# Second product of eight experts: W2 held in the array and slots streamed, with rows turned back one expert later

### What is the reference?

```python
C = int(CAP_FACTOR * S / E)                # 320 slots for each of 8 experts
...
xin = x_pad[idx]                           # (8, 320, 256)
h = jax.nn.relu(jnp.einsum('ecd,edh->ech', xin, w1) + b1[:, None, :])   # 1024 hidden
out = jnp.einsum('ech,ehd->ecd', h, w2) + b2[:, None, :]
...
final = jnp.zeros((S + 1, d), xf.dtype).at[idx.reshape(-1)].add(out.reshape(-1, d))[:S]
```

### What was edited?

The second product now holds 128x128 blocks of W2 and streams the 320 slots, for two blocks of output features, with the hidden blocks in the outer loop. Features therefore come out along the partitions: VectorE adds the bias as one value per partition into `yT_sb`, TensorE turns it back into rows in `turn_rows` (in the next expert, after its fourth hidden block; for the last expert at the end), and ScalarE copies the rows to `y_sb` in `rows_out`, behind the sixth, seventh and eighth activation. The turned rows use banks 4 and 5, which the slots also use. The second parts of W2 move from GpSimd to VectorE. The store of an expert's rows is issued in the next expert. b2 comes in with the other rows that are turned into columns, and its broadcast over the partitions goes. The loops over experts are written out. The declarations are left out here.

```diff
@@ -360,7 +361,7 @@
 
             def store_rows(e, j):
                 rows_e = experts_dram[bass.ds(e * CAP, CAP), :]
-                sp.wait_ge(y_ready, MT * e + MT)
+                sp.wait_ge(row_ready, MT * e + MT)
                 sp.dma_start(rows_e[0:(MT - 1) * P, :].rearrange("(m p) d -> p m d", p=P),
                              y_sb[:, j, 0:MT - 1, :]).then_inc(y_out[j], 16)
                 sp.dma_start(rows_e[(MT - 1) * P:CAP, :], y_sb[0:MTAIL, j, MT - 1, :]).then_inc(y_out[j], 16)
@@ -383,18 +384,17 @@
             def expert(e, j, slots=True, w1_too=True, w2_too=True):
                 if w2_too:
                     next_w2(e + 1)
+                if e >= 1:
+                    store_rows(e - 1, 1 - j)
                 if w1_too:
                     next_w1(e + 2)
                 if slots:
                     sp.wait_ge(xin_turned, DC * e + DC)
                     load_slots(e + 2, j)
-                store_rows(e, j)
-
-            with sp.Fori(0, E // 2 - 1) as k:
-                for j in range(2):
-                    expert(2 * k + j, j)
-            expert(E - 2, 0, slots=False, w1_too=False)
-            expert(E - 1, 1, slots=False, w1_too=False, w2_too=False)
+
+            for e in range(E):
+                expert(e, e % 2, slots=e + 2 < E, w1_too=e + 2 < E, w2_too=e + 1 < E)
+            store_rows(E - 1, (E - 1) % 2)
 
             ov = out.rearrange("t p d -> p t d")
             for g in range(NG - 1):
@@ -486,17 +486,6 @@
                     norm2(i - 3)
                 if 7 <= i < NB + 7:
                     scatter(i - 7)
-
-
-            def split_w2(e):
-                for k in range(2):
-                    pool.wait_ge(w2_hi_ready, 2 * e + (k + 1))
-                    half = slice(k * H2, (k + 1) * H2)
-                    pool.tensor_tensor(w2_lo[:, half, :], w2_raw[:, half, :], w2_hi[:, half, :].bitcast(F32),
-                                       ALU.subtract).then_inc(w2_lo_ready, 1)
-
-            with pool.Fori(0, E) as e:
-                split_w2(e)
 
 
             pool.wait_ge(gath_zeroed, 1)
@@ -747,7 +736,7 @@
                     if isinstance(e, int) and e == 0:
                         act.wait_ge(logits_done, NB)
                     else:
-                        act.wait_ge(y_done, MT * e)
+                        act.wait_ge(y_done, DC * e)
                 half = slice(k * H2, (k + 1) * H2)
                 nc.scalar.copy(w2_hi[:, half, :], w2_raw[:, half, :]).then_inc(w2_hi_ready, 1)
 
@@ -764,6 +753,17 @@
                         nc.scalar.copy(h_hi[:, f, :], h_ring[:, f % 4, :]).then_inc(h_hi_act, 1)
                     if f == 1:
                         w2_first(e, 1)
+                    if f >= FC - MT and e >= 1:
+                        rows_out(e - 1, f - (FC - MT))
+
+            def rows_out(e, m):
+                if m == 0:
+                    act.wait_ge(y_turned, e + 1)
+                    if e >= 2:
+                        act.wait_ge(y_out[e % 2], 32 * (e // 2))
+                n = P if m < MT - 1 else MTAIL
+                at = m % 2 * D
+                nc.scalar.copy(y_sb[0:n, e % 2, m, :], bank[4 + m // 2][0:n, at:at + D]).then_inc(row_ready, 1)
 
             def expert(e, j, follows=True):
                 w2_first(e, 0)
@@ -773,13 +773,10 @@
                     w1_first(e + 1)
 
             slots_hi(0)
-            expert(0, 0)
-            expert(1, 1)
-            with act.Fori(1, E // 2 - 1) as k:
-                for j in range(2):
-                    expert(2 * k + j, j)
-            expert(E - 2, 0)
-            expert(E - 1, 1, follows=False)
+            for e in range(E):
+                expert(e, e % 2, follows=e + 1 < E)
+            for m in range(MT):
+                rows_out(E - 1, m)
 
 
             def split_h(q, g, source):
@@ -1253,6 +1250,12 @@
                     vec.tensor_tensor(xT_lo[:, c, :], bank[4 + c][:, 0:CAP], xT_hi[:, c, :].bitcast(F32),
                                       ALU.subtract).then_inc(xT_lo_ready, 1)
 
+            def w2_second(e, k):
+                dve.wait_ge(w2_hi_ready, 2 * e + (k + 1))
+                half = slice(k * H2, (k + 1) * H2)
+                vec.tensor_tensor(w2_lo[:, half, :], w2_raw[:, half, :], w2_hi[:, half, :].bitcast(F32),
+                                  ALU.subtract).then_inc(w2_lo_ready, 1)
+
             VEC_HI = [f for f in range(FC) if f % 4 != 3]
 
             def hidden(e):
@@ -1271,35 +1274,30 @@
                         vec.tensor_copy(h_hi[:, f, :], h_ring[:, f % 4, :]).then_inc(h_hi_dve, 1)
                     if f >= 1:
                         second(f - 1)
+                    if f in (2, 4):
+                        w2_second(e, f // 2 - 1)
                 second(FC - 1)
 
-            def result(e, j, m):
-                n = P if m < MT - 1 else MTAIL
-                dve.wait_ge(y_done, MT * e + (m + 1))
-                bb = b2_row[0:n, bass.ds(e, 1), :].rearrange("p a d -> p (a d)")
-                vec.tensor_tensor(y_sb[0:n, j, m, :], bank[6 + (MT * j + m) % 2][0:n, 0:D], bb, ALU.add).then_inc(y_ready, 1)
-
-            def expert(e, j, first=False, follows=True):
+            def result(e, c):
+                dve.wait_ge(y_done, DC * e + (c + 1))
+                if e >= 1:
+                    dve.wait_ge(y_turned, e)
+                at = B2 + DC * e + c
+                vec.tensor_scalar(yT_sb[:, c, :], bank[6 + c][:, 0:CAP], cols[:, at:at + 1], None,
+                                  ALU.add).then_inc(yT_ready, 1)
+
+            def expert(e, j, follows=True):
                 hidden(e)
                 if follows:
                     slots_lo(e + 1, 1 - j)
                     w1_second(e + 1, 0)
-                if not first:
-                    dve.wait_ge(y_out[j], 16 * e - 16 * j)
-                result(e, j, 0)
-                if follows:
                     w1_second(e + 1, 1)
-                result(e, j, 1)
-                result(e, j, 2)
-
-            dve.wait_ge(b2_in, 16)
+                for c in range(DC):
+                    result(e, c)
+
             slots_lo(0, 0)
-            expert(0, 0, first=True)
-            expert(1, 1, first=True)
-            with dve.Fori(1, E // 2 - 1) as k:
-                for j in range(2):
-                    expert(2 * k + j, j)
-            expert(E - 2, 0)
+            for e in range(E - 1):
+                expert(e, e % 2)
 
 
             dve.wait_ge(w1_lo_ready, DC * E)
@@ -1755,6 +1753,8 @@
                         pe.wait_ge(vT_copied, 2 * DC)
                     else:
                         pe.wait_ge(xT_lo_ready, DC * e - DC + (c + 1))
+                        if c == 0 and e >= 2:
+                            pe.wait_ge(row_ready, MT * (e - 1))
                     for m in range(MT):
                         n = P if m < MT - 1 else MTAIL
                         ins = turn(bank[4 + c][:, m * P:m * P + n], xin[0:n, j, m, c * P:(c + 1) * P], n)
@@ -1775,41 +1775,46 @@
                         mm(dst, w1_hi[:, c, fs], xT_lo[:, c, :], start=False, stop=False)
                         ins = mm(dst, w1_lo[:, c, fs], xT_hi[:, c, :], start=False, stop=(c == DC - 1))
                     ins.then_inc(h_done, 1)
-
-            def results(e, j, first=False):
+                    if f == 3 and e >= 1:
+                        turn_rows(e - 1)
+
+            def results(e):
+
+                if e == 0:
+                    pe.wait_ge(rank_read, NB // 2)
+                else:
+                    pe.wait_ge(yT_ready, DC * e)
+                for f in range(FC):
+                    pe.wait_ge(h_lo_ready, FC * e + (f + 1))
+                    pe.wait_ge(w2_lo_ready, 2 * e + (f // H2 + 1))
+                    for c in range(DC):
+                        dst, cs = bank[6 + c][:, 0:CAP], slice(c * P, (c + 1) * P)
+                        mm(dst, w2_hi[:, f, cs], h_hi[:, f, :], start=(f == 0), stop=False)
+                        mm(dst, w2_lo[:, f, cs], h_hi[:, f, :], start=False, stop=False)
+                        ins = mm(dst, w2_hi[:, f, cs], h_lo[:, f, :], start=False, stop=(f == FC - 1))
+                        if f == FC - 1:
+                            ins.then_inc(y_done, 1)
+
+            def turn_rows(e):
+
+                pe.wait_ge(yT_ready, DC * e + DC)
+                pe.wait_ge(xT_lo_ready, DC * min(e + 1, E - 1) + DC)
+                if e >= 1:
+                    pe.wait_ge(row_ready, MT * e)
                 for m in range(MT):
                     n = P if m < MT - 1 else MTAIL
-                    if first and m < 2:
-                        pe.wait_ge(rank_read, NB // 2)
-                    else:
-                        pe.wait_ge(y_ready, MT * e + m - 1)
-                    dst, ms = bank[6 + (MT * j + m) % 2][0:n, 0:D], slice(m * P, m * P + n)
-                    for f in range(FC):
-                        if m == 0:
-                            pe.wait_ge(h_lo_ready, FC * e + (f + 1))
```

(50 more changed lines are left out.)

### What did one profiled run look like?

The page is one execution under the profiler, slowest core; times in us unless marked ns, Lnnn a source line. Parts: engine busy times, 40 slices in busy tenths (PEclk is TensorE's granted clock), DMA queues, the critical chain, the costliest instruction groups (busy, mean ns, idle before and its releaser), DMA issues.

```text
span 473.9 us, 8960 instructions
## 1 busy us (share of the span) xinstructions
PE 420.8 (89%) x2681; PEld 352.7 (74%) x2681; DVE 362.9 (77%) x1155; ACT 276.2 (58%) x682; POOL 224.1 (47%) x211
## 2 busy tenths in 40 slices
PE   1867999999999599999999999958888889989994
PEld 0634777777765399999999999546766778869773
DVE  5728989999764475796697678068998789989985
ACT  1748988888424273564556445125666378587670
POOL 5303234878766334034124304288885376656620
PEclk9986999999977789999999999979999899999999
DMA  9996000111000424545636420121100000000014
GB/s 258 245 364 237 1 1 2 58 55 40 28 20 25 147 90 146 168 155 164 215 93 224 148 90 30 50 89 55 39 20 2 1 0 3 1 0 0 0 36 143
DMA packets 34431, 40.79 MB, mean 86 GB/s; under 512 B 7630, under 2 KB 30182, under 8 KB 34264
## 3 DMA queue, kind: packets, MB, share of 16 engines
q1 hardware_dynamic: 29064, 32.41, 21.4%
q0 software_dynamic: 3728, 7.86, 5.1%
q10 hardware_dynamic: 1600, 0.05, 0.2%
HBM read 31.93 MB, written 11.53 MB: 92 GB/s over the span
## 4 chain that ended last, share of the span: by engine, by line
PE 63%; issue 9%; DVE 9%; POOL 9%; ACT 5%; DMA 3%; DVEq 0%; SPq 0%; POOLq 0%; ACTq 0%
PE bank L1525 7%; PE bank L1611 6%; POOL gath L510 6%; PE bank L1626 6%; PE bank L1791 5%; PE bank L1792 5%; PE bank L1793 5%; PE bank L1774 4%; PE bank L1775 4%; PE bank L1776 4%; PE bank L1599 3%; PE bank L1688 2%; POOL rstd L527 2%; PE bank L1926 2%; PE bank L1596 2%
## 5 line engine op out<-in xcount | busy, mean ns | idle before, releaser
L495 POOL TENSOR_TENSOR w_lo<-w_raw,w_hi 128x1024 fp32r<-128x1024 f32 x16 | 38.9, 2448 | 93.8 <-ACT w_hi L752 93.8
L1791 PE MATMUL bank<-w_hi,h_hi 128*128 128x256 f32 (+1 forms) x192 | 55.2, 287 | 0.1
L1792 PE MATMUL bank<-w_lo,h_hi 128*128 128x256 f32 (+1 forms) x192 | 53.8, 280 | 0.0
L1793 PE MATMUL bank<-w_hi,h_lo 128*128 128x256 f32 (+1 forms) x192 | 53.8, 280 | 0.0
L1271 DVE CAST h_hi<-h_ring 128x320 fp32r<-128x320 f32 x48 | 44.3, 934 | 11.3 <-ACT h_ring L760 11.3
L760 ACT ACTIVATE h_ring<-bank,b_cur 128x320 f32<-128x320 f32 x64 | 32.2, 527 | 22.4 <-DVE h_lo L1265 15.4
L510 POOL DMA_INDIRECT gath<-experts_dram,dest x32 | 33.9, 1060 | 22.3 <-DMA experts_dram<-y_sb 14.4
L1626 PEld LDWEIGHTS bank<-v_aug,scratch 128*128 128x128 f32 x256 | 33.4, 191 | 14.4 <-issue 10.9
L521 POOL TENSOR_TENSOR hg_lo<-xnT,hg_hi 128x512 fp32r<-128x512 f32 x24 | 31.0, 1296 | 23.5 <-ACT hg_hi L791 23.5
L1774 PE MATMUL bank<-xT_hi,w_hi 128*128 128x320 f32 x128 | 40.7, 318 | 1.1 <-issue 1.1
L464 POOL TENSOR_TENSOR small<-small,mhalf 128x8 f32<-128x8 f32 x16 | 26.6, 1665 | 31.0 <-DVE small L1056 31.0
(11 more groups left out here) (221 smaller groups left out, 1306.5 us busy)
## 6 DMA issues: line engine op xcount, KB each, us to landing
w_raw<-in_L_ffn_w SPq DMA_DIRECT2D x16, 1024.0 KB, 5.5
slots_dram<-zero_row POOLq DMA_DIRECT2D x1, 2560.0 KB, 15.0
xres<-in_x SPq DMA_DIRECT2D x4, 512.0 KB, 7.7
ctx_tok<-in_ctx SPq DMA_DIRECT2D x4, 512.0 KB, 8.5
xin<-slots_dram SPq DMA_DIRECT2D x8, 256.0 KB, 4.9
experts_dram<-y_sb SPq DMA_DIRECT2D x8, 256.0 KB, 3.1
wraw<-in_L_ffn_qweights SPq DMA_DIRECT2D x6, 256.0 KB, 10.5
out_x<-o_sb SPq DMA_DIRECT2D x3, 512.0 KB, 2.9
```

Of the source, the lines that this page charges most:

```text
L495: pool.tensor_tensor(w2_lo[:, half, :], w2_raw[:, half, :], w2_hi[:, half, :].bitcast(F32), ALU.subtract).then_inc(w2_lo_ready, 1)
L1791: mm(dst, h_hi[:, f, ms], w2_hi[:, f, :], start=(f == 0), stop=False)
L1792: mm(dst, h_hi[:, f, ms], w2_lo[:, f, :], start=False, stop=False)
L1793: ins = mm(dst, h_lo[:, f, ms], w2_hi[:, f, :], start=False, stop=(f == FC - 1))
```

### What were the times without the change?

| | |
|---|---|
| time, median of 3 runs | 475.92 us (470.75 to 476.79) |
| the profiled execution | 475.74 us, span 473.9 us |
| TensorE matmul (PE) busy | 420.8 us, 89% |
| VectorE (DVE) busy | 362.9 us, 77% |
| ScalarE (ACT) busy | 276.2 us, 58% |
| GpSimd (POOL) busy | 224.1 us, 47% |
| expert stage | about 165 to 301 us of the span |
| share of the three lines of the second product in the chain that ended last | 5% each |

### What was expected?

The prediction took TensorE to bound the expert stage, busy for all 16.70 us of one expert. Its terms, -12 + 7 + 9.6 + 3 - 1, gave about +6.5 us, so 482 us, range 476 to 487.

### What happened to the run time?

Change in run time: +2.3%.

The changed kernel takes 483.62 us (median of 4 runs, 483.32 to 483.79) against 474.07 us (median of 4, 470.75 to 476.79) for the kernel before: a ratio of 1.023, 95% interval 1.017 to 1.029. It is slower by 9.5 us, clear of the noise; whether by more than 2% the interval leaves open. The ratios here and further down leave out slow runs, those over 1.5% above the fastest of their kernel (2 of the 13 runs of the kernel before further down), so they differ a little from the quotients of the medians. The profiled execution took 483.67 us, with a span of 481.9 us where that of before was 473.9 us.

The account below looks back on a forecast made before the run.

Parts of the forecast that it names:

- TensorE limits the stage, and the new layout is cheaper: Expert stage: TensorE busy all 16.70 us per expert; second product as 48 matmuls saves 1.5 us per expert, 12 in eight.
- The wait for the row copies, 1.6 us in six experts: Before the next slots' turns, TensorE waits for ScalarE's third row copy: about 1.6 us in six experts, 9.6 us.
- The six turns of the rows, 1.0 us per expert: TensorE's added turns of the result rows: about 1.0 us in each of seven experts, 7 us.
- The end, 3 us more: Before the last store, two adds, six turns and three copies replace one add of 0.42: about 3 us more.
- The last expert, 1 us less: The last expert loses about 1 us of its waits for hidden parts.
- VectorE can take W2's second parts: VectorE takes two subtractions of 1.22 us, has at most 15.6 us of work, less than the period; casts stop awaiting GpSimd.
- The other side, about 473 us if the row copies came free in time: Row copies free before TensorE reaches the slots: the 9.6 us vanish, kernel about 473 us; faster by over 2%: chance 0.04.
- The outcome held most likely, within 2%: Whole kernel's time within 2% of the one before: chance 0.75, against 0.21 for slower by over 2%.

### Why the time came out as it did

The forecast was 482 us, in a range of 476 to 487; measured were 483.62 us. The main cause of the slowdown: TensorE, which limits the expert stage, was made to wait 1.47 us in each of six experts, because the turned rows and the next slots share two banks and ScalarE empties them only behind the eighth activation and a cast. With the copies moved ahead of the eighth activation, and nothing else, the kernel took 469.8 us in place of 483.6, and ended 0.6% faster than the kernel before (median 473.95 beside it, ratio 0.994).

- **TensorE limits the stage, and the new layout is cheaper.** That held. The second product takes 7.14 us as 48 matmuls of 320 columns where 72 of 256 took 8.57. With the wait taken out, the period of one expert was 16.20 us against 16.70 before.
- **The wait for the row copies, 1.6 us in six experts.** It was forecast at 9.6 us in all. Between the starts of TensorE's matmuls it measured 1.62 us, six times, 9.7 us; of it TensorE stood idle for 1.47, 8.8 us in all. Mechanism and size held.
- **No effect on the clock was in the sum.** This is the step that missed. In two of the six experts matmuls after the wait ran at the lower clock level, 1.2 GHz, their starts 0.27 us apart in place of 0.15, which made each of these experts 1.5 us longer, 3.0 us in all. With the wait filled by nine matmuls whose result is not used, the clock stayed at 1.00 in all six, and in the trace of the experts just these 3.0 us went (the medians went from 483.6 to 478.8 us, with a stretch ahead of the experts that also differed). Why the clock fell in these two and not in the other four stays open. The Trainium skill, TensorE: Matmul & The Clock Gate, section "A second HAM failure mode: psum-queue depth-cycling", describes a TensorE that stands still briefly between groups of matmuls and swings between its two clock levels; this trace agrees, with two experts of 19.1 us at a granted clock of 0.91 beside four of 17.58 at 1.00.
- **The six turns of the rows, 1.0 us per expert.** Over-sized: they took 0.66 us. The forecast took about the price of the slots' turns (1.08 us), which read other tiles; seven times 0.34 us is 2.4 us too much. Why the turns of the rows are cheaper is not shown.
- **The end, 3 us more.** Over-sized too: from the start of the last matmul of the experts to the issue of the store it took 0.76 us before and 2.82 after, 2.1 more.
- **The last expert, 1 us less.** That held. Before, waits for hidden parts stretched its second product to 9.55 us from first to last start, against 8.47 in a full expert; after, it took 6.89 against 7.00.
- **VectorE can take W2's second parts.** That held: its busy time fell from 13.13 to 11.61 us per expert, since its casts no longer last as long as GpSimd's subtractions beside them. With the subtractions of the changed kernel back on GpSimd it took 493.5 us, and one cast 2.52 us in place of 0.32. The Trainium skill, GPSIMD Engine Reference, section "1. Specifications", says that GpSimd's interfaces to SBUF are shared with VectorE and contend with VectorE's instructions in a 2-port mode or with two SBUF inputs. The cast that lasts as long as the subtraction beside it (2.48 us) agrees as to the contention; in which mode a cast with its one input runs, no row shows.
- **The other side, about 473 us if the row copies came free in time.** With the copies one activation earlier that is what happened, at 469.8 us.

So the sum came close partly by luck: the 3.0 us of half clock that it left out were made up for by 2.4 us too much for the row turns and 0.9 us too much for the end.

The two traces add up like this. From the first matmul of the experts to the first gather it took 139.85 us before (164.26 to 304.11) and 146.05 after (165.41 to 311.46), 6.2 more. The six full experts give 8.3 (four at +0.88, two at +2.4), the end 2.1. The first expert, which turns no rows, gives back 2.1: 1.4 by its second product, and 0.6 because the half clock that it begins with ended sooner. The last one, which waits for no copy, gives back 2.0. The other 1.8 of the 8.0 us between the spans lie outside the stage, 1.2 ahead and 0.6 behind, and no run shows that they come of the change. The forecast was 6.5 us more than 475.9; the measured median is 7.7 us above that and 9.5 above 474.07, the median of before with a fourth run. The outcome held most likely, within 2%, is left open by the ratio of 1.023 (1.017 to 1.029).

### What carries over to other kernels?

When a result is turned back through banks that the next stage also needs, ask which instruction empties those banks and what stands ahead of it in its engine's order: here one activation earlier was worth 11.4 us in the trace and 13.8 in the medians. A wait on an engine that is otherwise full costs its own length and can cost the clock behind it, here 1.5 us in two of six experts, so it is priced at both levels. Work on GpSimd is judged by what it does to VectorE's instructions beside it, here a cast of 2.52 us in place of 0.32, and not by GpSimd's idle share.

### What did the runs show of the hardware?

- A wait of 1.47 us in an otherwise full stretch of TensorE was followed by half clock in two of six cases, one of 2.50 us in five of six, and one of 0.15 us (the filled wait) or 0.08 us (the copies moved ahead) in none of six, in one trace of each kernel. Each fall cost about 1.5 us, whichever the wait.
- Six turns of 128 partitions by 128 or 64 columns took 0.66 us with the result as input (features along the partitions) and 1.19 us with the slots as input (slots along the partitions), at the same granted clock of 1.00. Why is not shown.
